# Column attention on one core: projection steps redistributed and the prologue reordered

**Trace summary.** The page is one execution under the profiler, slowest core; times in us unless marked ns, Lnnn a source line. Parts: engine busy times, 40 slices in busy tenths (PEclk is TensorE's granted clock), DMA queues, the critical chain, the costliest instruction groups (busy, mean ns, idle before and its releaser), DMA issues.

```text
span 207.3 us, 8218 instructions
## 1 busy us (share of the span) xinstructions
PE 187.2 (90%) x3273; PEld 136.5 (66%) x3275; DVE 144.4 (70%) x351; ACT 102.8 (50%) x190; POOL 69.4 (33%) x106
## 2 busy tenths in 40 slices
PE   7959978989999999999899899999999999999862
PEld 2556454867677767768677677777676786767651
DVE  2454654949849859759678498598597695867941
ACT  0212368555566374484565455663745745563210
POOL 8402264632612804605416226128046061000000
PEclk9975799999999999999999999999999999999997
DMA  5910000000010000100100100100001001001011
GB/s 142 229 7 3 0 0 0 5 3 5 0 30 3 16 13 5 28 0 0 25 0 0 25 0 0 25 0 11 14 0 25 0 0 25 3 3 28 3 25 25
DMA packets 3777, 3.78 MB, mean 18 GB/s; under 512 B 1440, under 2 KB 3232, under 8 KB 3760
## 3 DMA queue, kind: packets, MB, share of 16 engines
q1 hardware_dynamic: 3088, 2.69, 5.7%
q10 hardware_dynamic: 640, 0.81, 1.7%
q0 software_dynamic: 32, 0.03, 0.1%
HBM read 1.96 MB, written 1.57 MB: 17 GB/s over the span
## 4 chain that ended last, share of the span: by engine, by line
PE 70%; ACT 9%; issue 4%; DVE 2%; ACTq 0%
PE mix L736 13%; PE turned_scores L772 10%; PE scores L717 10%; PE proj L673 9%; PE back_and_out L753 9%; PE back_and_out L763 8%; PE proj L686 5%; ACT probsT L395 4%; ACT gate L381 4%; PE proj L664 3%; PE proj L694 3%; ACT v_sb L375 0%; DVE gated L509 0%; DVE shifts L482 0%; DVE row_max L477 0%
## 5 line engine op out<-in xcount | busy, mean ns | idle before, releaser
L395 ACT ACTIVATE probsT<-turned_scores 128x512 f32<-128x512 f32 x48 | 28.7, 598 | 53.0 <-PE turned_scores L772 51.8
L736 PEld LDWEIGHTS mix<-v_sb,probsT 64*64 64x64 f32 x1536 | 29.8, 134 | 16.9 <-issue 14.1
L477 DVE TENSOR_REDUCE row_max<-scores 128x8 f32<-128x512 f32 x48 | 33.2, 691 | 5.9 <-PE scores L717 4.5
L736 PE MATMUL mix<-v_sb,probsT 64*64 64x33 f32 x1536 | 31.0, 219 | 4.6 <-ACT probsT L395 4.5
L482 DVE TENSOR_TENSOR shifts<-scores,row_max 128x512 f32<-128x512 f32 x48 | 33.2, 691 | 2.0
L717 PE MATMUL scores<-z_sb,xt 64*64 64x256 f32 x384 | 31.8, 401 | 1.0 <-ACT z_sb L371 0.8
L290 POOL TENSOR_TENSOR xn<-xn,ln_neg 128x256 f32<-128x256 f32 x11 | 6.7, 612 | 67.1 <-DVE ln_neg L446 67.1
L772 PE MATMUL turned_scores<-ident,shifts 128*128 128x128 f32 x192 | 28.9, 273 | 0.0
L457 DVE TENSOR_TENSOR xsplit<-proj,xsplit 64x512 fp32r<-64x512 f32 x12 | 8.3, 695 | 27.4 <-ACT xsplit L360 27.4
L673 PE MATMUL proj<-xsplit,wz 128*128 128x512 f32 x90 | 26.7, 417 | 0.8 <-DVE xsplit L457 0.8
L371 ACT ACTIVATE z_sb<-proj 128x512 f32<-128x512 f32 x45 | 24.4, 598 | 0.3 <-PE proj L673 0.3
(11 more groups left out here) (119 smaller groups left out, 234.3 us busy)
## 6 DMA issues: line engine op xcount, KB each, us to landing
out_y<-x_sb SPq DMA_DIRECT2D x24, 64.0 KB, 2.0
x_sb<-in_x ACTq DMA_DIRECT2D x2, 256.0 KB, 4.8
x_sb<-in_x SPq DMA_DIRECT2D x2, 256.0 KB, 5.7
x_sb<-in_x SPq DMA_DIRECT2D x2, 128.0 KB, 6.4
x_sb<-in_x ACTq DMA_DIRECT2D x2, 128.0 KB, 6.7
wqk_in<-in_L_conv_wq SPq DMA_DIRECT2D x1, 64.0 KB, 6.8
wqk_in<-in_L_conv_wk SPq DMA_DIRECT2D x1, 64.0 KB, 6.9
w_in<-in_L_conv_wv SPq DMA_DIRECT2D x1, 64.0 KB, 6.5
```

Source lines behind the costliest of these rows:

```text
L395: nc.scalar.activation(probsT[:, kn % 2, :, :].rearrange("p q s -> p (q s)"), TURN[:], ACT.Exp).then_inc(probsT_ready, 1)
L477: nc.vector.reduce_max(row_max[:, k % 2, :].rearrange("p (h q) -> p h q", h=2), by_head, axis=AXIS.X).then_inc(max_ready, 1)
L736: done = nc.tensor.matmul(mix[r * S:r * S + S, h2, q * VW:q * VW + VW], probsT[rows, kn % 2, q, r * S:r * S + S], v_sb[rows, b, r, t, q, : ...
```

**Timings so far.**

- measured time, median of 3: 209.26 us
- the profiled execution: 209.21 us, span 207.3 us, mean granted clock 0.968
- TensorE (PE) busy: 187.2 us, 90% of the span
- VectorE (DVE) busy: 144.4 us, 70%
- ScalarE (ACT) busy: 102.8 us, 50%
- GpSimd (POOL) busy: 69.4 us, 33%
- granted TensorE clock by stretch: 0.82 in 10 to 15 us, 0.50 in 15 to 20, 0.66 in 20 to 25, 1.00 from 25 to 200
- TensorE busy by stretch: 3.73 of 5 us in 25 to 30, 3.68 of 5 in 30 to 35, 18.0 to 19.3 of 20 in each stretch from 40 to 200

**Computes.**

```python
def _L0_conv_ref(msa_act, msa_mask, ln_g, ln_b, wq, wk, wv, wg, bg, wo, bo):
    x = jnp.swapaxes(msa_act, -2, -3)
    mask = jnp.swapaxes(msa_mask, -1, -2)
    bias = (1000000000.0 * (mask - 1.0))[..., :, None, None, :]
    x = _layernorm(x, ln_g, ln_b)
    shp = x.shape[:-1]
    gate = jax.nn.sigmoid((x @ wg + bg).reshape(*shp, H, AC))
    q = (x @ wq).reshape(*shp, H, AC) * factor
    k = (x @ wk).reshape(*shp, H, AC)
    v = (x @ wv).reshape(*shp, H, AC)
    aff = jnp.einsum('brshc,brthc->brhst', q, k) + bias
    w = jax.nn.softmax(aff, axis=-1)
    out = jnp.einsum('brhst,brthc->brshc', w, v) * gate
    out = out.reshape(*shp, H * AC) @ wo + bo
    return jnp.swapaxes(out, -2, -3)
...
x = x + _L0_conv_ref(_gn(x), ...)
```

**Modification.** A group's projections are filled in other steps. Before: both gates and the next split at the end of step 0, z0 and z1 at the end of step 1, z2 and z3 at the end of step 2, and the next group's v in step 3. After: v of the group itself and gate0 in step 0, gate1 and the next split in step 1, z0 and z1 at the end of step 2, z2 and z3 in step 3. A step now has three places: behind the mix, between the return transposition and the transposition of the scores (new), and at the end. ScalarE empties the first two ahead of the exponential. VectorE does its part of the split in step 2 behind the row maximum, where it was at the head of step 1.

In the prologue, the product that spreads the variance stands ahead of the weight transpositions, seven filler products stand ahead of the mean, the wq by wk products and their copies come ahead of the folding of wv and wg, the fillers of three products go, five become four, and the first group's z1 and z3 are copied by VectorE instead of ScalarE.

```diff
-SLOT_USES = [[[], [("gate0", 0), ("gate1", 0), ("split", 1)]], [[], [("z0", 1), ("z1", 1)]],
-             [[], [("z2", 1), ("z3", 1)]], [[("v0", 1), ("v1", 1)], []]]
+SLOT_USES = [[[("v0", 0), ("v1", 0)], [], [("gate0", 0)]], [[], [("gate1", 0)], [("split", 1)]],
+             [[], [], [("z0", 1), ("z1", 1)]], [[], [("z2", 1), ("z3", 1)], []]]
...
-        def slot_uses(k, first, last):
+        def slot_uses(k, last):
 
             last_group = last and k >= TPI - TPG
-            uses = [[use for use in place if k < TPI and not (last_group and use[1])] for place in SLOT_USES[k % TPG]]
-            if first and k == 0:
-                uses[0] = [("v0", 0), ("v1", 0)]
-            return uses
+            return [[use for use in place if k < TPI and not (last_group and use[1])] for place in SLOT_USES[k % TPG]]
...
@@ ScalarE
+            act.wait_ge(prod_done, 2)
+            for i in range(4):
+                nc.scalar.activation(wz[:, 0, :].rearrange("p (f i c) -> p f i c", f=2, i=4)[:, :, i, :],
+                                     PRODUCT_BANKS[i][:, 0:2 * C].rearrange("p (f c) -> p f c", f=2), ACT.Copy).then_inc(wz_hi, 1)
+
             act.wait_ge(w_done, 1)
...
-            act.wait_ge(prod_done, 2)
-            for i in range(4):
-                nc.scalar.activation(wz[:, 0, :].rearrange("p (f i c) -> p f i c", f=2, i=4)[:, :, i, :],
-                                     PRODUCT_BANKS[i][:, 0:2 * C].rearrange("p (f c) -> p f c", f=2), ACT.Copy).then_inc(wz_hi, 1)
...
-                    for u, later in uses[0]:
+                    for u, later in uses[0] + uses[1]:
                         empty(u, it, k // TPG + later)
...
-                    for u, later in uses[1]:
+                    for u, later in uses[2]:
                         empty(u, it, k // TPG + later)
...
             empty("split", 0, 0)
-            for u in USES[1:5]:
-                empty(u, 0, 0)
+            empty("z0", 0, 0)
+            empty("z2", 0, 0)
...
@@ VectorE
-                    if i == 1 and k < TPI and not (last and k >= TPI - TPG):
-                        split_lo(it, k // TPG + 1)
-
                     if k < TPI:
                         dve.wait_ge(scores_done, j + 1)
...
                                              axis=AXIS.X).then_inc(max_ready, 1)
+                        if i == 2 and not (last and k >= TPI - TPG):
+                            split_lo(it, k // TPG + 1)
                         dve.wait_ge(max_ready, j + 1)
...
-            split_lo(0, 0)
             keep_weights_lo()
             keep_consts()
+            split_lo(0, 0)
             mean(1)
+            for u in ("z1", "z3"):
+                dve.wait_ge(filled[place(u, 0)], through(u, 0, 0))
+                nc.vector.tensor_copy(z_sb[:, 0, int(u[1]), :], proj_bank(u, 0, 0)).then_inc(emptied[place(u, 0)], 1)
             variance(1)
...
@@ TensorE
+            keep_busy(bank[6], 7)
             pe.wait_ge(center_ready, 1)
             pe.wait_ge(gn_step, 1)
             nc.tensor.matmul(bank[6][:, 0:1], center[:], gn_mv[:, 0:1], start=True, stop=True).then_inc(gn_sum, 1)
             nc.tensor.matmul(bank[7][:, 0:1], group_avg[:], gn_mv[:, 0:1], start=True, stop=True).then_inc(gn_sum, 1)
+            pe.wait_ge(gn_step, 3)
+            nc.tensor.matmul(bank[6][:, 1:2], group_avg[:], gn_sq[:], start=True, stop=True).then_inc(gn_sum, 1)
             pe.wait_ge(wqk_here, 16 * 2)
...
             turn.then_inc(wT_done, 1)
-            pe.wait_ge(gn_step, 3)
-            nc.tensor.matmul(bank[6][:, 1:2], group_avg[:], gn_sq[:], start=True, stop=True).then_inc(gn_sum, 1)
             pe.wait_ge(const_ready, 5)
-            keep_busy(bank[5], 3)
...
-            pe.wait_ge(w_here, 16 * 2)
-            for n in range(2):
-                folded = nc.tensor.matmul(bank[2][:, n * HC:(n + 1) * HC],
...
-            pe.wait_ge(const_ready, 5)
-            pe.wait_ge(wT_kept, 2)
             products(0)
             products(1)
+            pe.wait_ge(w_here, 16 * 2)
+            for n in range(2):
+                folded = nc.tensor.matmul(bank[2][:, n * HC:(n + 1) * HC],
...
                 elif u == "v0":
...
-                    pe.wait_ge(emptied[place("split", n)], through("split", it, n))
...
+                    for u, later in uses[1]:
+                        fill(u, it, k // TPG + later)
+
                     for kn in tiles_of(k, LAG_TURN, first, last):
...
-                    for u, later in uses[1]:
+                    for u, later in uses[2]:
                         fill(u, it, k // TPG + later)
 
             keep_busy(bank[6], 7)
             fill("split", 0, 0)
             pe.wait_ge(wz_lo, 5)
-            keep_busy(bank[6], 5)
+            keep_busy(bank[6], 4)
```

More of the change, by code:

```diff
@@ L386, in iteration @@
                     j, g, i = TPI * it + k, GPI * it + k // TPG, k % TPG
-                    uses = slot_uses(k, first, last)
-                    for u, later in uses[0]:
+                    uses = slot_uses(k, last)
+                    for u, later in uses[0] + uses[1]:
                         empty(u, it, k // TPG + later)
@@ L626, in _ @@
             spread.then_inc(gn_sum, 1)
-            pe.wait_ge(w_here, 16 * 2)
-            for n in range(2):
-                folded = nc.tensor.matmul(bank[2][:, n * HC:(n + 1) * HC],
-                                          affine[:, 2 - 2 * n:4 - 2 * n, :].rearrange("p n c -> p (n c)"),
-                                          w_in[:, n, :], start=True, stop=True)
-            folded.then_inc(w_done, 1)
             def products(f):
@@ L640, in products @@
                 prod.then_inc(prod_done, 1)
-            pe.wait_ge(const_ready, 5)
-            pe.wait_ge(wT_kept, 2)
             products(0)
             products(1)
+            pe.wait_ge(w_here, 16 * 2)
+            for n in range(2):
+                folded = nc.tensor.matmul(bank[2][:, n * HC:(n + 1) * HC],
+                                          affine[:, 2 - 2 * n:4 - 2 * n, :].rearrange("p n c -> p (n c)"),
+                                          w_in[:, n, :], start=True, stop=True)
+            folded.then_inc(w_done, 1)
             pe.wait_ge(gn_step, 5)
```

**Forecast.** TensorE was taken to bound the kernel; 5 to 6.5 us from eleven groups, about 1 from the first group and 1 to 1.5 from the prologue gave 7 to 9, less some for VectorE: 201.0 us, range 197.5 to 205.0.

**After the run.** The edit saved 2.6% of the run time.

The changed kernel takes 203.33 us (median of 4, 203.23 to 203.64) against 209.16 us before: ratio 0.9737, 95% interval 0.9696 to 0.9778. It is 5.83 us faster; 8.2 us was forecast. The span of the profiled execution fell from 207.3 to 201.3 us.

A forecast was written before the change was run, and what follows sets the result against it.

The forecast's parts named there:

- Gate0 and the split: Each group: the next split's wait for ScalarE to empty gate0 should go, 0.47 us a group.
- The mix and the exponential: Mix behind the v projection: its wait for the exponential, blamed on two v copies, should go, 0.24 us a group.
- What z2 and z3 give back: Step 3: the next group's scores wait for z3's copy, giving back about 0.1 to 0.3 us a group.
- One us in the first group: First group: second tile's scores no longer stand behind gate1 and a 0.66 us split, gaining about 1 us.
- The prologue: Before the first split: earlier variance product and wz's copies off VectorE's way gain 1 to 1.5 us, despite half-clock fillers.
- z1 and z3 copied by VectorE: First group: copying z1 and z3 on VectorE was expected to give no visible gain.
- VectorE's split between row maximum and subtraction: Step 2: VectorE's split part between row maximum and subtraction would cost some of the gain, no size given.
- The way to a slower kernel: Exponential and scores wait behind z's copies every group, 0.9 us or more, prologue gives nothing: about 211 us; slower 0.05.

**Why the forecast had the direction and the wait, and overstated the sum.**

The main cause of the 5.83 us is that TensorE no longer waits once a group for ScalarE to empty gate0 before it fills the next split. With only the two gates moved forward in the kernel before, and every step's work the same, that wait of 0.47 us a group was gone, the split took 0.44 us again instead of 0.65, and the kernel took 205.82 us instead of 209.16: 3.34 us, 0.40 us a group. The rest is v's move (0.17 us a group where it was made alone) and the prologue (first scores at 27.31 us, and at 28.13 with the new steps behind the old prologue; 203.33 and 203.85 us, which the intervals of 0.4 and 0.9% do not tell apart), less what the new order gave back. The other wait of the forecast, the mix's for the exponential, made room for one of about the same price.

- **Gate0 and the split: right.** The forecast said that a step between them takes the wait away. It was 4.2 us over nine groups (50 to 180 us) in the trace of before and is not in the trace after. The Trainium skill ("Perfetto Trace Analysis", section "Optimization Strategy") says that a gap which keeps repeating on the engine that should be busy can mean too few buffers; the trace agrees in part: all nine projections share two PSUM banks and the gap came once a group, but here another order of the fills took it away without another bank.
- **The mix and the exponential: the listed wait went, the reason was wrong, and nothing was won.** The forecast blamed v's two copies on ScalarE. They held nothing up: in groups 3 to 12 the exponential starts 0.63 to 0.64 us after its transposition starts, in the kernel before, with only v moved away, and, where ScalarE had been idle 0.56 us, with z2 and z3 moved up behind the mix of the changed kernel's step 3. An exponential takes 0.60 us and about 0.14 to TensorE; the scores alone, 0.59 us of the chain, don't cover that. In the changed kernel the wait is not listed because the scores themselves now come later, behind z3's copy. From the start of the transposition to that of the mix it is 1.37 to 1.64 us before and 1.45 to 1.65 after.
- **What z2 and z3 give back: mis-sized.** The forecast had 0.1 to 0.3 us a group and measured is 0.48. It took the transposition's record of 0.60 us as the cover for z3's copy. In the chain the four products take 0.44 us, as their record starts (93.97) before that of the products ahead of them ends (94.13); and between the end of the copy and the scores lie another 0.1 to 0.35 us, for which the forecast had no term. A second return was not in the forecast: z1 follows the split closely and its weight load waits 0.3 us for the split's bank, so z0 and z1 take 1.15 us instead of 0.93.
- **The restart after a wait was left out.** A split behind a wait took 0.65 us of the chain, one without 0.44; a mix 0.67 and 0.44. The Trainium skill ("TensorE: Matmul & The Clock Gate", section "Step-by-step: what each phase is for") says that in a stream one product's drain lies under the fill of the next, so that an isolated product pays for it; the trace agrees in direction, by these 0.21 and 0.23 us, and no run shows whether the drain is all of it. With them the account of a group nearly closes: 0.47 + 0.24 + 0.21 + 0.23 = 1.15 us go; 0.48 for z3, 0.07 for the scores' restart (0.66 instead of 0.59) and 0.22 for z1 come, 0.77 us; and v's products take 0.90 us instead of 1.01 to 1.04. That is 0.49 to 0.52 us net (some hundredths less, as the mix behind the late scores takes 0.46 to 0.49 and not 0.44), and the groups went from 14.43 to 13.94 us. That this lies in the forecast's 0.45 to 0.6 us a group is luck: what it left out on the two sides nearly cancels.
- **One us in the first group: there, but taken back at the end.** The forecast expected it because the second tile's scores no longer stand behind gate1 and a split. They did come 1.43 us sooner after the first (2.93 us instead of 4.36), and the later steps of the group, which carry part of that work, are 0.50 us longer: the first group is 0.93 us shorter. But last group and drain are 0.95 us longer, for which the forecast had no term, so first and last together gain nothing. The second group's v (1.0 us of products) left the first group, and the last group now bears its own: with only v moved the first group was 0.44 us shorter and last group and drain 0.64 longer. The remaining 0.49 and 0.31 us came with the other moves and were not separated. The step judged a shift of work within a loop by the end where it leaves.
- **The prologue: right in size.** 1 to 1.5 us were forecast, and the first scores come 1.13 us earlier (they start at 28.13 to 28.45 us in the three traces with the old prologue, at 26.72 to 27.31 in the four with the new). As the forecast said, the fillers at half clock cap it: the tiles for the first split are ready 2.27 us earlier (20.59 us), the split starts 1.23 us earlier (22.20). The granted clock was 0.50 from 15 to 20 us before and is 0.55 after. Whether fewer fillers would give the 1.6 us or lose clock later was not tried.
- **z1 and z3 copied by VectorE: right.** The first scores start 0.82 us after the last z product's end before and 0.83 after.
- **VectorE's split between row maximum and subtraction: no loss.** With the split back in step 0 and the subtraction at the head of a step 1 without projections, the scores waited 0.74 us a group for VectorE and the kernel took 217.89 us. In the changed kernel no such wait is in the list.
- **The way to a slower kernel did not come:** it needed 0.9 us of waits behind z a group and nothing from the prologue, and 0.48 us came.

In the sum 5 to 6.5 us were forecast for eleven groups and 4.9 are there in groups 2 to 11, 1.1 of 1 to 1.5 for the prologue, and 0 of 1 for the first group once the last is counted with it.

**What to carry to other kernels.**

When a few buffers are passed in turn between a busy engine and the one that empties them, find for each fill what stands between the emptying it waits for and itself, and put about a copy's time of other products there; count the restart behind a wait as well as the wait. Read how much time an instruction covers from its step in the chain, not from its record. Where work moves across a group's boundary, look at the first and the last group together: what one no longer has the other may have to do.

**What the hardware showed that was not expected.**

The same products take different shares of the chain by where they stand, with no wait of TensorE listed: v's 32 products 1.01 to 1.04 us in step 3 and 0.90 in step 0, the gates' four 0.93 us at the end of a step and 1.12 behind the mix, the four of z2 and z3 likewise 1.12 behind the mix. No run isolates the reason.
